# Where VectorE loads 32 block numbers into registers in a four-layer kernel

## The chip, the cores and the metric

The program runs on one core of a Trainium2 chip. The time is that of one launch in device microseconds (us); of several launches the median is given. The engines are TensorE (PE in the profile; PEld is its loading of weights), VectorE (DVE), ScalarE (ACT), GpSimd (POOL) and SyncE (SP), whose queue issues the large transfers. DVEq and the like are an engine's own instruction queue, which handles register instructions.

## The reference, cut to what matters

64 blocks of 32 tokens, each 512 wide, go through four residual layers in float32:

```python
x = x + L0_ffn(L0_cond(x, ...))   # long convolution, then a 512x512 product
x = x + L1_ffn(L1_cond(x, weight, adapter_ids))
x = x + L2_ffn(L2_cond(x, ...))   # experts, then attention over 128 slots
x = x + L3_ffn(L3_cond(x, ...))   # gating over the blocks, then a product

# the second layer (L1), where the change lies
c = einsum('bij,bkj->bik', x, weight[adapter_ids])   # one of 16 matrices for each block
gate, up = c @ dq(w1).T, c @ dq(w2).T                # 512 -> 1376, weights quantized to 16 levels
out = (silu(gate) * up) @ dq(w3).T                   # 1376 -> 512
```

## The kernel before, in words

The activations X stay on the chip, 128 rows by 4 chunks by 2048 tokens; a quarter (TW = 512 tokens, tb = 0 to 3) is the unit of most products. The tokens of one block stand side by side, S = 32 of them.

For the second layer the 64 blocks are sorted by their adapter. The tensor `order` holds, sorted place by sorted place, which block stands there. The layer is computed in sorted order, so that its result has to be added to X block by block: sorted place i of quarter tb goes to the 32 columns of block `order[tb*16 + i]`. An engine that does this needs the block's number in a register: `value_load` reads one number, and the address of the operand is formed from it (`bass.ds(b * S, S)`).

Each engine runs a program of its own in the order in which it is written, and waits for others on counting semaphores. The order around the change is written out by hand:

- The 44 up and gate products (TensorE `up`, ScalarE's SiLU at L752, VectorE's product `hidden`, L1549 to L1568) fill the slots H. After the last, VectorE has six small operations that prepare later layers (L1576 to L1582); `link` and its shorthands `tt` and `ts` (L1305 to L1315) make VectorE wait for the end of each before it goes on.
- The down projection (1376 to 512) takes two quarters at a time (p = 0, then 1) with seven products instead of eight, after Strassen and Winograd. TensorE (`step`, L988 to L1033) takes them in the order of `PRODUCTS`, "1263754", each for two halves of the outputs (o = 0, 1). Products 1 and 2 need no sum. Product 6 waits at L1006 for the sums S2 and T2, product 3 at L1009 for S4, product 7 at L1014 to L1018 for sums of products 1 and 2, for one copy and for T3, product 5 for U1.
- VectorE makes these sums (`mix`, L1595, its count is `d_mix`), in the order of L1657 to L1679: S1 and S2 from the weights, T1 and T2 (`sums1`), S4 in two parts, the sums of product 2 (`first_sums`), T4 (`sums4`), the weight difference A21, T3 (`sums3`), then `middle_sums`: u1 plus product 6, and u1 plus product 7. `last_sums` follows with products 5 and 3. Then come the same for p = 1.
- In `middle_sums`, between the part for product 6 and that for product 7, stands `load_places` (L1585 to L1587, called at L1636): 16 value loads for quarter 2 at p = 0, 16 for quarter 3 at p = 1.
- At the end of the stage VectorE adds quarters 2 and 3 to X in `add_back` (L1589 to L1592), 64 instructions that use these registers; GpSimd adds quarters 0 and 1 with loads of its own (L644 to L652). TensorE goes on with the third layer when both are done (L1074, L1075).

What the diff touches and what surrounds it on VectorE is, cut:

```python
L1582  link(V.tensor_copy(lim4[...], lim[...]))
L1654  dve.wait_ge(s["d_h"], TB * NH)
L1657  mix(S1, A21, A22, ALU.add)
L1659  mix(S2, S1, A11, ALU.subtract)
L1660  sums1(0)
       ...
L1667  middle_sums(0)
       ...
L1677  middle_sums(1)
```

Of the kernel before, what the change touches and what calls it, by code (L numbers as in the profile page):

```python
# [17 lines left out]
NB, S, D = 64, 32, 512  # L18
TOK = NB * S
DC = D // P  # L20
TB = 4
TW = TOK // TB
# [66 lines left out]
def build(nc, A, out):  # L89
    ctx = ExitStack()  # L90
    with ctx:
        def sb(name, shape, dt=f32):
            return ctx.enter_context(nc.sbuf_tensor(name, shape, dt))
# [80 lines left out]
        order = sb("order", [1, NB + ADAPT + 1 + NGR], i32)  # L174
# [269 lines left out]
        def done_step(p, kind, o):  # L444
            return NPROD * p + PRODUCTS.index((kind, o)) + 1
# [855 lines left out]
        def _(dve):  # L1301
# [3 lines left out]
            def link(ins):  # L1305

                count[0] += 1
                ins.then_inc(s["v_step"], 1)
                dve.wait_ge(s["v_step"], count[0])
# [218 lines left out]
            for n in range(TB * DC):  # L1528
                tb, oc = n // DC, n % DC
# [50 lines left out]
            link(V.tensor_copy(ilen[hi64, 0:1], lc_i[hi64, :]))  # L1580
            link(V.reciprocal(ilen[hi64, 1:2], ilen[hi64, 0:1]))
            link(V.tensor_copy(lim4[:, :].rearrange("p (a r) -> p a r", a=DC), lim[:, :].unsqueeze(1).to_broadcast([E, DC, RANK])))  # L1582
            places = {}

            def load_places(tb):  # L1585
                n = TW // S
                places[tb] = [dve.value_load(order[0:1, tb * n + i:tb * n + i + 1], min_val=0, max_val=NB - 1) for i in range(n)]  # L1587

            def add_back(tb, ocs, src):  # L1589
                for i, b in enumerate(places[tb]):  # L1590
                    dve.tensor_tensor(X[:, ocs, bass.ds(b * S, S)], X[:, ocs, bass.ds(b * S, S)],
                                      src[:, :, i * S:(i + 1) * S], ALU.add).then_inc(s["d_x2"], 1)  # L1592

            def mix(o, a, b, op):
                V.tensor_tensor(o, a, b, op).then_inc(s["d_mix"], 1)  # L1595
# [24 lines left out]
            def read(kind, o):  # L1620
                return ps[:, BANK1[kind] + o, :]
# [8 lines left out]
            def middle_sums(p):  # L1630

                for o in range(OH):
                    dve.wait_ge(s["p_down"], done_step(p, "6", o))
                    dve.wait_ge(s["d_mix"], MIX["C11", p, o])
                    mix(u1[o], u1[o], read("6", o), ALU.add)
                load_places(TB - 2 + p)  # L1636
                for o in range(OH):
                    dve.wait_ge(s["p_down"], done_step(p, "7", o))
                    dve.wait_ge(s["d_mix"], MIX["U1", p, o])
                    mix(fo[2 * p][:, OH + o, :], u1[o], read("7", o), ALU.add)  # L1640
# [24 lines left out]
            mix(A21, A11, A21, ALU.subtract)  # L1665
            sums3(0)
            middle_sums(0)  # L1667
            for o in range(OH):
                last_sums(0, o)
# [5 lines left out]
            first_sums(1)  # L1675
            sums4(1)
            middle_sums(1)  # L1677
            last_sums(1, 0)
            last_sums(1, 1)  # L1679
            dve.wait_ge(s["d_mix"], MIX_N)  # L1680
            dve.wait_ge(s["l_back"], 16 * TB)
            add_back(TB - 2, slice(0, DC), fo[2])
            add_back(TB - 1, slice(0, DC), fo[3])
            dve.wait_ge(s["d_x2"], NB // 2)
            for o in range(OH):
                dve.wait_ge(s["p_down"], done_step(1, "4", o))
                add_back(TB - 2, slice(OH + o, OH + o + 1), ps[:, BANK1["4"] + o:BANK1["4"] + o + 1, :])
# [157 lines left out]
            for n in range(TB * DC):  # L1845
                tb, oc = n // DC, n % DC
# [50 lines left out]
```

## Time and profile before

| | us |
|---|---|
| median of 3 runs | 920.82 |
| lowest and highest of them | 915.82, 922.36 |
| the profiled execution, its time | 922.36 |
| the profiled execution, its span | 920.5 |
| TensorE busy | 866.4 |
| VectorE busy | 632.6 |
| mean granted clock of TensorE | 0.992 |

The span runs from the first to the last instruction that the profile has; the time also holds what lies around it, here 1.9 us. Times in the rows are microseconds from the start of the span, unless marked ns. A float32 matmul stands as two records of TensorE, each with a weight load. In the rows a tensor has the name of the buffer in which it lies: S1 and S2 are in W2T, T1 and T2 in W1T, S4 in W2T and T, T3 in X, u1 in Yp.

### The profile page before, as it was taken

Reading aid. Unit: us, or ns where it says so; the run is one execution under the profiler, and the core shown is the slowest. Engines: PE = TensorE matmul, PEld = TensorE weight load, DVE = VectorE, ACT = ScalarE, POOL = GpSimd, SP = SyncE. Lnnn points to the kernel's source line nnn. Section 1 sums busy time; section 2 is a strip of 40 time slices with the busy share of each in tenths; the row PEclk is TensorE's granted clock in tenths of the full one; section 3 lists DMA queues with packets and bytes.
Section 4 is the critical chain, followed back from the end, with each engine's and each line's share of the span. In section 5 each row is a group of like instructions: output and inputs, shape, how many; then the busy total and the mean of one; then the engine's idle time right before and its main releaser. Section 6 shows DMA issues by size and latency. Waiting matters only on the chain.

```text
span 920.5 us, 10382 instructions
## 1 busy us (share of the span) xinstructions
PE 866.4 (94%) x3221; PEld 465.2 (51%) x3222; DVE 632.6 (69%) x985; ACT 388.6 (42%) x462; POOL 90.1 (10%) x128
## 2 busy tenths in 40 slices
PE   0299999999999999999999999999999999999998
PEld 0197448998444444444444444444445555454443
DVE  7889998887998988898998654342453254168444
ACT  2014647886777666776867410000012223250200
POOL 6100007900000000000000000003201011100000
PEclk9999999999999999999999999999999999999999
DMA  6864237561000000010000110032110000002022
GB/s 195 316 238 168 100 115 257 200 216 38 24 23 24 17 1 31 31 32 1 32 1 0 43 63 1 0 105 79 29 47 1 1 0 1 1 0 46 1 91 91
DMA packets 32953, 61.20 MB, mean 66 GB/s; under 512 B 5865, under 2 KB 8249, under 8 KB 31689
## 3 DMA queue, kind: packets, MB, share of 16 engines
q1 hardware_dynamic: 32200, 60.50, 19.1%
q0 software_dynamic: 704, 0.10, 0.2%
q8 instruction: 25, 0.41, 0.2%
q14 instruction: 24, 0.19, 0.1%
HBM read 51.07 MB, written 8.47 MB: 65 GB/s over the span
## 4 chain that ended last, share of the span: by engine, by line
PE 86%; DVE 11%; issue 1%; DMA 1%; ACT 1%; SPq 0%; ACTq 0%; POOL 0%; POOLq 0%; DVEq 0%
PE ps L863 83%; DVE acc L1468 2%; DVE T L1468 2%; PE ps L904 1%; PE ps L1178 1%; DVE W2T L1312 1%; DVE W2T L1318 1%; DVE W2T L1315 1%; DVE raw L1446 0%; DVE amax L1439 0%; DMA T<-kpad 0%; DVE W1T L1312 0%; DMA kpad<-W2T 0%; DMA W2T<-in_A_imag 0%; DVE W2T L1370 0%
## 5 line engine op out<-in xcount | busy, mean ns | idle before, releaser
L687 ACT ACTIVATE above<-raw,cst 128x1024 bf16<-128x1024 f32 (+2 forms) x225 | 271.7, 1231 | 123.0 <-DVE acc L1468 47.1
L863 PE MATMUL ps<-Yp,W3T 128*128 (+1 forms) x740 | 159.4, 370 | 3.0 <-DVE Yp L1481 1.6
L863 PE MATMUL ps<-Up,W2T 128*128 128x512 f32 (+1 forms) x404 | 160.6, 593 | 0.0
L1468 DVE SCALAR_TENSOR_TENSOR acc<-above,acc 128x1024 f32<-128x1024 bf16 (+2 forms) x112 | 148.2, 1323 | 17.8 <-ACT above L687 14.3
L863 PE MATMUL ps<-Up,W1T 128*128 128x512 f32 x344 | 157.2, 600 | 3.0 <-DVE Up L1567 1.9
L863 PEld LDWEIGHTS ps<-Yp,W3T 128*128 128x128 f32 x740 | 102.2, 191 | 54.8 <-issue 52.2
L1468 DVE SCALAR_TENSOR_TENSOR T<-above,T 128x1024 f32<-128x1024 bf16 (+1 forms) x84 | 114.3, 1360 | 15.4 <-ACT above L687 12.4
L863 PEld LDWEIGHTS ps<-Up,W2T 128*128 128x128 f32 (+1 forms) x404 | 66.5, 177 | 85.8 <-issue 85.8
L863 PEld LDWEIGHTS ps<-Up,W1T 128*128 128x128 f32 x344 | 64.8, 192 | 83.6 <-issue 77.6
L863 PE MATMUL ps<-X,W3T 128*128 128x512 f32 (+1 forms) x176 | 80.2, 610 | 0.0
L863 PE MATMUL ps<-W1T,W2T 128*128 128x512 f32 (+1 forms) x144 | 36.0, 436 | 34.0 <-DVE W2T L1411 34.0
L863 PE MATMUL ps<-X,W2T 128*128 128x512 f32 x140 | 61.3, 594 | 0.0
L863 PEld LDWEIGHTS ps<-X,W3T 128*128 128x128 f32 (+1 forms) x176 | 33.7, 195 | 45.5 <-issue 43.4
L1595 DVE TENSOR_TENSOR Yp<-Yp,ps 128x512 f32<-128x512 f32 x14 | 9.4, 687 | 63.1 <-PE ps L863 63.1
L650 POOL TENSOR_TENSOR X<-X,Yp x16 | 6.7, 452 | 448.8 <-issue 448.8
L863 PE MATMUL ps<-Up,W3T 128*128 128x256 f32 (+3 forms) x196 | 45.5, 388 | 0.0
L752 ACT ACTIVATE Yp<-ps 128x512 f32<-128x512 f32 x40 | 23.5, 589 | 48.6 <-PE ps L863 48.6
L863 PEld LDWEIGHTS ps<-W1T,W2T 128*128 128x128 f32 (+1 forms) x144 | 16.1, 162 | 52.8 <-DVE W2T L1411 33.7
L863 PEld LDWEIGHTS ps<-X,W2T 128*128 128x128 f32 x140 | 26.3, 190 | 31.8 <-issue 31.8
L863 PEld LDWEIGHTS ps<-Up,W3T 128*128 128x128 f32 (+1 forms) x196 | 30.9, 191 | 13.4 <-issue 12.5
L641 POOL COPY Yp<-X x44 | 34.5, 833 | 1.9 <-issue 1.9
L1729 DVE TENSOR_TENSOR Up<-Up,ps 128x512 f32<-128x512 f32 x4 | 2.8, 688 | 41.4 <-PE ps L1140 41.4
(327 smaller groups left out, 860.6 us busy)
## 6 DMA issues: line engine op xcount, KB each, us to landing
W3T<-in_wa SPq DMA_DIRECT2D x8, 1024.0 KB, 5.9
raw<-in_w SPq DMA_DIRECT2D x20, 256.0 KB, 3.1
W3T<-kpad SPq DMA_DIRECT2D x9, 512.0 KB, 3.9
Up<-in_xconv SPq DMA_DIRECT2D x4, 1024.0 KB, 11.4
X<-in_xT SPq DMA_DIRECT2D x1, 4096.0 KB, 23.3
W1T<-in_wa SPq DMA_DIRECT2D x4, 1024.0 KB, 6.2
xkeep<-X SPq DMA_DIRECT2D x4, 1024.0 KB, 4.5
X<-xkeep SPq DMA_DIRECT2D x4, 1024.0 KB, 9.0
```

Of the source, the lines that this page charges most:

```text
L641: pool.tensor_copy(Y[:, :, bass.ds(t * (4 * S) + i * S, S)], X[:, :, bass.ds(b * S, S)]).then_inc(s["g_xs"], 1)
L650: pool.tensor_tensor(X[:, :, bass.ds(b * S, S)], X[:, :, bass.ds(b * S, S)], fo[tb][:, :, bass.ds(t * (4 * S) + i * S, S)], ALU.add).then_ ...
L687: nc.scalar.activation(above[0:h, m % 2, 0:w], raw[0:h, u % 2, 0:w], ACT.Relu, scale=STEEP, bias=cst[0:h, C_BND + i:C_BND + i + 1]).then_i ...
L752: nc.scalar.activation(sg[n % 2][0:h, :], ps[0:h, n % 2, :], ACT.Silu).then_inc(s["a_silu"], 1)
L863: return nc.tensor.matmul(o, l, r, start=start, stop=stop, **kw)
L904: last = nc.tensor.transpose(dst, src, ident[0:h, 0:h])
L1178: last = nc.tensor.transpose(ps[:, BANKS_ST[t], c * P:(c + 1) * P], Y[:, c, tile(tb, t)], ident)
L1312: link(V.tensor_tensor(o, a, b, op))
L1315: link(V.tensor_scalar(o, a, x, y, op0, op1))
L1318: link(V.scalar_tensor_tensor(out=o, in0=a, scalar=x, in1=b, op0=op0, op1=op1))
L1468: V.scalar_tensor_tensor(out=ac, in0=src, scalar=float(STEPS[i]), in1=ac, op0=ALU.min, op1=ALU.add).then_inc(s["m_used"], 1)
L1595: V.tensor_tensor(o, a, b, op).then_inc(s["d_mix"], 1)
```

## The change

The loads of all 32 block numbers are made in one piece, where `places` is set up: after the six small operations and ahead of the first sum S1. They are taken out of `middle_sums`. `add_back` uses the same numbers from another list. Nothing else differs.

```diff
--- before.py
+++ after.py
@@ -1580,14 +1580,12 @@
             link(V.tensor_copy(ilen[hi64, 0:1], lc_i[hi64, :]))
             link(V.reciprocal(ilen[hi64, 1:2], ilen[hi64, 0:1]))
             link(V.tensor_copy(lim4[:, :].rearrange("p (a r) -> p a r", a=DC), lim[:, :].unsqueeze(1).to_broadcast([E, DC, RANK])))
-            places = {}
-
-            def load_places(tb):
-                n = TW // S
-                places[tb] = [dve.value_load(order[0:1, tb * n + i:tb * n + i + 1], min_val=0, max_val=NB - 1) for i in range(n)]
+            NS2 = TW // S
+            places = [[dve.value_load(order[0:1, tb * NS2 + i:tb * NS2 + i + 1], min_val=0, max_val=NB - 1) for i in range(NS2)]
+                      for tb in (TB - 2, TB - 1)]
 
             def add_back(tb, ocs, src):
-                for i, b in enumerate(places[tb]):
+                for i, b in enumerate(places[tb - (TB - 2)]):
                     dve.tensor_tensor(X[:, ocs, bass.ds(b * S, S)], X[:, ocs, bass.ds(b * S, S)],
                                       src[:, :, i * S:(i + 1) * S], ALU.add).then_inc(s["d_x2"], 1)
 
@@ -1633,7 +1631,6 @@
                     dve.wait_ge(s["p_down"], done_step(p, "6", o))
                     dve.wait_ge(s["d_mix"], MIX["C11", p, o])
                     mix(u1[o], u1[o], read("6", o), ALU.add)
-                load_places(TB - 2 + p)
                 for o in range(OH):
                     dve.wait_ge(s["p_down"], done_step(p, "7", o))
                     dve.wait_ge(s["d_mix"], MIX["U1", p, o])
```

## Rows read from the trace of the kernel before

The rows of a window (the last three of group 9) have these columns: the stretch and its length; busy time and number of instructions of TensorE, of its weight loads, of VectorE, ScalarE and GpSimd; TensorE's mean granted clock; the share of the DMA engines; GB/s.

**Rows 1.** The page: busy time (share) xinstructions; chain that ended last by engine.

```profile
PE 866.4 (94%) x3221; PEld 465.2 (51%) x3222; DVE 632.6 (69%) x985; ACT 388.6 (42%) x462; POOL 90.1 (10%) x128
...
PE 86%; DVE 11%; issue 1%; DMA 1%; ACT 1%; SPq 0%; ACTq 0%; POOL 0%; POOLq 0%; DVEq 0%
```

**Rows 2.** Chain in order of time, 500 to 720 us: start, length, what.

```profile
530.38 136.01 PE ps L863 x318
...
676.18 0.03 issue
```

**Rows 3.** Timeline of VectorE, its holes: start, length, form [idle before <-releaser].

```profile
580.22 0.69 DVE L1595 TENSOR_TENSOR Yp<-Yp,ps 128x512 f32<-128x512 f32 x1 [14.67 <-PE ps L863]
...
647.19 0.69 DVE L1595 TENSOR_TENSOR Yp<-Yp,ps 128x512 f32<-128x512 f32 x1 [14.77 <-PE ps L863]
```

**Rows 4.** L1587, duration ns min/median/max, first and last start: 560 to 575, 620 to 650.

```profile
L1587 DVEq TENSOR_LOAD <-order x16: 296/298/311, 564.8 to 574.0; - x16
L1587 DVEq FUSED_REGOPS  x16: 183/183/190, 565.1 to 574.3; - x16
L1587 DVEq SEQ_ASSERT  x16: 23/23/23, 565.3 to 574.5; - x16
...
L1587 DVEq TENSOR_LOAD <-order x16: 296/298/313, 631.7 to 641.3; - x16
...
L1587 DVEq SEQ_ASSERT  x16: 23/23/23, 632.3 to 641.8; - x16
```

**Rows 5.** L1531, the same view, the three loads of the first layer.

```profile
L1531 DVEq TENSOR_LOAD <-order x3: 304/306/557, 129.8 to 131.3; - x3
```

**Rows 6.** Timeline of VectorE, 532 to 570 us.

```profile
537.91 0.69 DVE L1560 TENSOR_TENSOR T<-Yp,ps 128x512 f32<-128x512 f32 x1 [7.38 <-ACT Yp L752]
...
539.68 0.22 DVE L1582 COPY lim<-lim 8x128 f32<-8x128 f32 x1
539.93 1.49 DVE L1595 TENSOR_TENSOR W2T<-W3T 128x1280 f32<-128x1280 f32 x1
...
542.87 3.09 DVE L1595 TENSOR_TENSOR W1T<-X,Yp 128x512 f32<-128x512 f32 x5
546.00 3.10 DVE L1595 TENSOR_TENSOR W1T<-X,W1T 128x512 f32<-128x512 f32 x5
...
549.89 0.68 DVE L1595 TENSOR_TENSOR T<-W3T,W2T 128x512 f32<-128x512 f32 x1
...
559.86 1.49 DVE L1595 TENSOR_TENSOR W3T<-W3T 128x1280 f32<-128x1280 f32 x1
561.26 3.10 DVE L1595 TENSOR_TENSOR X<-X 128x512 f32<-128x512 f32 x5
```

**Rows 7.** Timeline of weight loads: start of products 6, 3 and 7.

```profile
555.55 0.19 PEld L863 LDWEIGHTS ps<-W1T,W2T 128*128 128x128 f32 x1 [0.24 <-issue]
...
564.13 0.19 PEld L863 LDWEIGHTS ps<-X,W2T 128*128 128x128 f32 x1 [0.24 <-issue]
...
574.44 0.19 PEld L863 LDWEIGHTS ps<-X,W3T 96*128 96x128 f32 x1 [0.24 <-issue]
```

**Rows 8.** Timeline of GpSimd: the last additions of the stage.

```profile
653.44 1.69 POOL L650 TENSOR_TENSOR X<-X,Up  x4 [1.74 <-issue]
```

**Rows 9.** Groups at 47 to 48, 49 to 50; TensorE's timeline; windows (columns below).

```profile
L863 PE MATMUL ps<-Up,T 128*128 128x256 f32 x2 | 1.2, 688 | 0.0
...
L863 PE MATMUL ps<-Up,T 128*128 128x256 f32 x2 | 0.7, 407 | 0.0
...
42.38 7.87 PE L863 MATMUL ps<-Up,T 128*128 128x256 f32 x32 [4.07 <-DMA T<-kpad]
...
57.31 4.98 PE L863 MATMUL ps<-Up,T 128*128 128x256 f32 x32
...
676.00:680.00 4.00, 3.97 (x37) 2.19 (x36) 1.59 (x16) 1.37 (x4) 0.00 (x0) 0.57 0.61 232
870.00:878.00 8.00, 8.00 (x20) 3.29 (x19) 7.01 (x11) 0.00 (x0) 0.00 (x0) 0.57 0.18 68
84.00:86.00 2.00, 0.41 (x1) 0.30 (x2) 2.00 (x3) 0.83 (x1) 0.00 (x0) 1.00 0.28 66
```

## The prediction

> **What bounds the kernel now.** I read the busy shares and the chain that ended last first [rows 1]: TensorE is busy 94% of the span, and 86% of the chain is its own work. That is an average, so I looked next at the stage the change touches, the down projection, from 536 to 676 us. The chain in order of time [rows 2] has one piece of 136.01 us there, from 530.38 to 666.38, that is TensorE alone; the first thing that is not TensorE is 0.03 us of issue at 676.18. So between 530 and 676 us TensorE never waits, and every microsecond taken from it there is a microsecond of the end. VectorE on the other hand waits for TensorE in this stage, 14.67 us before its sum at 580.22 and 14.77 us before the one at 647.19 [rows 3]. These are the holes in which the kernel now does its loads: 16 between 564.8 and 574.5, 16 between 631.7 and 641.8 [rows 4].
>
> **What is removed.** The two groups of 16 loads between the sums of product 6 and of product 7. Each group lies wholly inside one of those holes [rows 3, 4]: the first ends 5.7 us ahead of the sum at 580.22, the second 5.4 us ahead of the one at 647.19, and both sums are released by TensorE, not by the loads. What is late next once the loads are gone is still TensorE. The gain is nothing; since TensorE has no wait in the whole stage, there is no stall that it could end. No instruction of the DMA queues or of GpSimd is moved, and the address arithmetic in add_back stays. Where 32 values are held at once is no difference either, as the 16 of the first group are still held when the second is loaded now.
>
> **What is added.** The same 32 loads in one piece, on VectorE's own queue, between the copy into lim4 (L1582) and the first weight sum S1. Behind them on the queue stand S1, S2, the five sums T1, the five T2, S4 and all that follows; who waits for these is TensorE, with product 6 for T2 (L1006) and with product 3 for S4. A load is three instructions of the queue [rows 4]: 298 ns, 183 ns and 23 ns, 0.504 us in all, but their starts lie further apart: (574.0 - 564.8)/15 = 0.61 us in the first group, (641.3 - 631.7)/15 = 0.64 us in the second. From first load to last assertion a group takes 9.7 us (564.8 to 574.5) and 10.1 us (631.7 to 641.8). I take the two groups as they stand, 19.8 us, and 0.1 us for the hand-over to S1: 19.9 us. The bounds: 32 x 0.504 = 16.1 us if the gaps went, and 32 x 0.75 = 24.0 us at the pace of VectorE's three loads in the first layer, whose starts lie (131.3 - 129.8)/2 = 0.75 us apart [rows 5]. I stay with the middle, since it is the same line on the same engine.
>
> Can they run beside other work? Ahead of them VectorE sat idle 7.38 us for ScalarE [rows 6]. But each of the six small operations L1576 to L1582 is followed by a wait for its own end, so the first load waits for the end of the copy at 539.68 + 0.22 = 539.90, where S1 now starts at 539.93 [rows 6]. The loads of today also started only when the wait ahead of them was met: 564.8, beside the second sum of product 6. So nothing hides them, and the block of sums moves from 539.93 to about 559.8.
>
> The Trainium skill puts it this way (Perfetto Trace Analysis, Sequencer Loop): an arithmetic instruction is pushed into a queue and waits there, while a control instruction is executed by the sequencer itself. That alone would let the sequencer reach the loads while the last product's SiLU was outstanding; the same page (Sequencer-only Instruction) has such an instruction wait for its semaphores ahead of its execution, by which the load's own wait would hold it. The first reading is the first rival below, the second is the forecast.
>
> **How much cover there is.** The sums VectorE does without waiting run from 539.93 to the end of T2 at 546.00 + 3.10 = 549.10 [rows 6]; TensorE starts product 6 with a weight load at 555.55 [rows 7]. So T2 is 6.45 us early today. With 19.9 us more it ends at 569.0, and TensorE, which will have finished product 2 at its old time (it needs no sum), waits 19.9 - 6.45 = 13.5 us. This is the new stall.
>
> Is there a second one? Behind T2 VectorE has S4, whose second part now ends at 549.89 + 0.68 = 550.57, the two sums of product 2, T4, the weight difference A21 and T3 [rows 6]. Moved by 19.9 us, S4 ends at 570.5. The rest now has no wait for TensorE in it: two sums of some 0.65 us, five for T4 like the five of T1 or T3 (3.1 us), A21 with 1.49 and T3 with 3.10 us make 9.0 us, so T3 ends near 579.5. Product 6 takes 555.55 to 564.13, 8.6 us, and product 3 until 574.44 [rows 7]; moved by 13.5 us they end at 577.6 and 587.9. Product 3 wants S4 (570.5), product 7 wants T3 (579.5, 8.4 us early), product 5 the sums of product 6, which follow T3 by 1.3 us. None waits. From there VectorE is back in its holes, and everything after, GpSimd's additions (the last four start at 653.44, and TensorE asks for them at 676.2 [rows 8, 2]) and the transfers among it, moves with TensorE. So the 13.5 us reach the end whole.
>
> **The clock.** TensorE will have done nothing for 13.5 us, and then starts dense work. What that costs is shown by three places [rows 9]. At 42.38 us, after 4.07 us idle and little before, matmuls of 128x256 still take 688 ns between 47 and 48 us, then 407 ns between 49 and 50 us. 32 matmuls take 7.87 us there, the same 32 of a later strip 4.98 us, so 2.9 us were lost. From 676 to 680 us, in a stretch of small matmuls, the granted clock is 0.57 on the mean: between its levels 1.00 (2.4 GHz) and 0.50 (1.2 GHz) that is 4 x 0.43/0.50 = 3.4 us at the low one. From 870 to 878 it is 0.57 again, 6.9 us. Half speed costs half the low time: 1.7 and 3.4 us. I take 2.6 us, the middle of 1.7 and 3.4 and near the 2.9 us of the case that is most alike; the bounds are 0 (between 84 and 86 us TensorE was busy only 0.41 of 2 us and the clock stayed at 1.00) and 3.4 us.
>
> The Trainium skill says the same of direction (TensorE: Matmul & The Clock Gate, Part 1): throttled is the default, activity releases it, and the penalty is the throttled time times one half. By a sum that knows only the waits the result would be 13.5 us; by this rule something comes on top, and the rows just read give its size.
>
> **Sum.** 13.5 + 2.6 = 16.1 us. The profiled execution took 922.36 us (span 920.5 and 1.9 around it), which makes 938.5; it is the slowest of the three shown, whose median is 920.82, so on the median's scale it is 936.9. I predict 937 us, 1.75% slower.
>
> **Rivals.**
> 1. *The loads run ahead of the sums' queue*, during VectorE's wait for ScalarE. For it: VectorE stood idle from 530.5 to 537.91 [rows 6]. Started at 530.6 the loads would end at 550.4, S1 would come 10.5 us late and TensorE 10.5 - 6.45 = 4.0 us late: 925 us. Started 4 us earlier still, at 526.5 or before, they would be hidden wholly by idle time and cover: 920.8 us, no change. Either way it isn't slower by 1%. Against: the wait behind each small operation. It decides if 32 loads delay S1 by less than 6.45 + 9.2 = 15.6 us. 6%.
> 2. *The loads are cheap in a row and the clock hardly falls*: 16.1 - 6.45 = 9.7 us, 930.5 us. For: the three pieces sum to only 0.504 us. Against: the gaps of 0.1 us are there within each group already [rows 4]. 5%.
> 3. *Slow loads*: each costs what the slowest one of the trace did, 557 ns instead of 298 [rows 5], so about 0.87 us with what stands around it, 28 us in all. TensorE then waits 28 - 6.45 = 21.6 us, and with 2.6 us of clock the time is 945 us. Against: all 32 loads of L1587 lie between 296 and 313 ns [rows 4]. 4%.
>
> That the removal gives something back (a shorter hole) I price at nothing, as worked out, and that the change does nothing at all lies in the first rival.
>
> **Chances.** Forecast 85%, its own range 932 to 941: 24.0 us of loads and 3.4 us of clock make 21 us, 941.8, and 16.1 us of loads with 2.6 us of clock make 12.3 us, 933.1, with the runs of one kernel spreading from 915.82 to 922.36. Rival 2 is within reach of the low end, so the range is 930 to 942. A measurement tells a change of about 1% (9.2 us) from none. Slower by over 1%: 94%; within 1%: 5%, the first rival nearly alone; faster by over 1%: 1%.
>
> **What would show it.** Right: the queue's loads on VectorE from about 540 to 560 us without a break, S1 at about 559.8, a wait of TensorE of 13 to 14 us until about 569 put down to VectorE's sum T2, a granted clock of 0.50 for some microseconds just after, no further wait of TensorE until 690, VectorE's two holes as long as now. Wrong: loads ahead of 539.9, a wait under 10 us, the clock at 1.00 after it, another wait at product 3 or 7, or a stage that shortens elsewhere.

## The result and the profile after

The changed kernel took 933.87 us (median of 4 runs, 932.97 to 934.77), the kernel before 919.56 us beside it (4 runs, 915.82 to 922.36): 14.3 us more, a ratio of 1.0158 with a 95% interval of 1.0118 to 1.0199. The profiled execution of the changed kernel took 933.23 us with a span of 931.5.

The page of the changed kernel, to be held against [rows 1]:

```profile
PE 864.3 (93%) x3221; PEld 464.0 (50%) x3222; DVE 632.3 (68%) x985; ACT 388.9 (42%) x462; POOL 89.1 (10%) x128
...
PE 82%; DVE 12%; DVEq 2%; issue 2%; DMA 1%; ACT 1%; SPq 0%; ACTq 0%; POOL 0%; POOLq 0%
```

TensorE has the same work and is busy 93 instead of 94% of the span; its part of the chain fell from 86 to 82%, and the missing part went to VectorE, its queue and issue. The view of waits, TensorE, 500 to 700 us (waited for, us in total, times, longest), which was empty before:

```profile
PE ps L863 <- DVE W1T L1593: 13.1, 1, 13.1
```

It is one wait of 13.1 us for one tensor: T2, in W1T. The loads (same columns as [rows 4]; L1584 is now their line):

```profile
L1584 DVEq TENSOR_LOAD <-order x32: 296/298/313, 537.8 to 557.1; - x32
L1584 DVEq FUSED_REGOPS  x32: 183/183/190, 538.2 to 557.5; - x32
L1584 DVEq SEQ_ASSERT  x32: 23/23/23, 538.4 to 557.7; - x32
```

All 32 stand in one piece: (557.1 - 537.8)/31 = 0.62 us from start to start, each with the same three pieces as before. Timeline of VectorE, to be held against [rows 3, 6]; this execution runs 2.1 us ahead of the one shown before when the stage begins (535.79 for 537.91):

```profile
535.79 0.69 DVE L1560 TENSOR_TENSOR T<-Yp,ps 128x512 f32<-128x512 f32 x1 [7.38 <-ACT Yp L752]
...
537.56 0.22 DVE L1582 COPY lim<-lim 8x128 f32<-8x128 f32 x1
557.86 1.49 DVE L1593 TENSOR_TENSOR W2T<-W3T 128x1280 f32<-128x1280 f32 x1 [20.09 <-issue]
...
563.93 3.10 DVE L1593 TENSOR_TENSOR W1T<-X,W1T 128x512 f32<-128x512 f32 x5
...
567.81 0.69 DVE L1593 TENSOR_TENSOR T<-W3T,W2T 128x512 f32<-128x512 f32 x1
...
574.02 3.10 DVE L1593 TENSOR_TENSOR X<-X 128x512 f32<-128x512 f32 x5
...
578.90 0.69 DVE L1593 TENSOR_TENSOR Yp<-Yp,ps 128x512 f32<-128x512 f32 x1 [1.19 <-PE ps L863]
594.36 0.69 DVE L1593 TENSOR_TENSOR Yp<-Yp,ps 128x512 f32<-128x512 f32 x1 [14.77 <-PE ps L863]
```

The lines to read are the second and the third: S1 starts 20.09 us after the copy into lim4 where it started 0.03 us after. The profile puts this on "issue", since a register instruction is no busy time. From S1 on, VectorE waits for nothing until the second sum of product 6 (578.90); the hole ahead of the sum at 594.36 is as long as it was. TensorE's timeline, product 6 in the kernel before, then products 1 and 2 and product 6 in the changed one:

```profile
555.97 8.75 PE L863 MATMUL ps<-W1T,W2T 128*128 128x512 f32 x20
...
534.96 19.05 PE L863 MATMUL ps<-Yp,W3T 128*128 128x512 f32 x44
567.08 11.78 PE L863 MATMUL ps<-W1T,W2T 128*128 128x512 f32 x20 [13.08 <-DVE W1T L1593]
```

The idle time is 13.08 us, and product 6 takes 11.78 us for 20 records, against 8.75 us before. The windows tell why (columns as in group 9 of the rows; the clock is the third from the right):

```profile
560.00:565.00 5.00, 0.00 (x0) 0.00 (x0) 4.97 (x8) 0.00 (x0) 0.00 (x0) 0.50 0.00 0
570.00:571.00 1.00, 1.00 (x3) 0.48 (x2) 1.00 (x3) 0.00 (x0) 0.00 (x0) 0.50 0.00 0
572.00:573.00 1.00, 1.00 (x2) 0.34 (x1) 1.00 (x3) 0.00 (x0) 0.00 (x0) 0.50 0.00 0
573.00:574.00 1.00, 1.00 (x4) 0.40 (x3) 1.00 (x1) 0.00 (x0) 0.00 (x0) 0.99 0.00 0
880.00:890.00 10.00, 9.20 (x34) 4.52 (x33) 6.50 (x10) 1.06 (x2) 0.00 (x0) 0.83 0.11 42
```

The granted clock has fallen to 0.50 by 560 us, while TensorE waits, and stays there until 573, 5.9 us into product 6; half of that time, 3.0 us, is what product 6 has over before. In the stage, then, the change costs 13.1 + 3.0 = 16.1 us. Counted from the start of the last product with SiLU to that of product 3 it is 16.3 us ((578.70 - 535.79) - (564.56 - 537.91)): the records of two matmuls overlap by 0.16 us where nothing is waited for, which the wait leaves out. The last line is a low stretch of another kind, to which the next section comes.

### The profile page after: what moved, and what is told of

Read it like the earlier page. It is cut to its first block, busy times and chain, and to the rows that moved or that the text cites. A ratio compares the mean times of both kernels' runs of the same rounds, so it can differ in the third digit from the quotient of the medians.

```text
span 931.5 us, 10381 instructions
## 1 busy us (share of the span) xinstructions
PE 864.3 (93%) x3221; PEld 464.0 (50%) x3222; DVE 632.3 (68%) x985; ACT 388.9 (42%) x462; POOL 89.1 (10%) x128
## 4 chain that ended last, share of the span: by engine, by line
PE 82%; DVE 12%; DVEq 2%; issue 2%; DMA 1%; ACT 1%; SPq 0%; ACTq 0%; POOL 0%; POOLq 0%
PE ps L863 80%; DVE acc L1468 2%; DVE T L1468 2%; DVEq L1584 2%; PE ps L904 1%; PE ps L1178 1%; DVE W2T L1312 1%; DVE W1T L1593 1%; DVE W2T L1318 1%; DVE W2T L1315 1%; DVE raw L1446 0%; DVE amax L1439 0%; DMA T<-kpad 0%; DVE W2T L1593 0%; DVE W1T L1312 0%
## 5 line engine op out<-in xcount | busy, mean ns | idle before, releaser
L1468 DVE SCALAR_TENSOR_TENSOR T<-above,T 128x1024 f32<-128x1024 bf16 (+1 forms) x84 | 114.3, 1361 | 15.4 <-ACT above L687 12.4
L863 PE MATMUL ps<-W1T,W2T 128*128 128x512 f32 (+1 forms) x144 | 39.1, 459 | 46.8 <-DVE W2T L1411 33.7
L863 PEld LDWEIGHTS ps<-Up,W3T 128*128 128x128 f32 (+1 forms) x196 | 30.9, 191 | 13.4 <-issue 12.5
```

The source lines that it names most:

```text
L863: return nc.tensor.matmul(o, l, r, start=start, stop=stop, **kw)
L1468: V.scalar_tensor_tensor(out=ac, in0=src, scalar=float(STEPS[i]), in1=ac, op0=ALU.min, op1=ALU.add).then_inc(s["m_used"], 1)
```

## Experiments

All are compared with the kernel before in the same series of runs. "Early" loads are those ahead of S1. The wait and the length of product 6 are of the profiled execution; "S1 late" is by how much more than 0.03 us it follows what stood ahead of it, or T2 where only T2 is moved.

| kernel | what differs | S1 late, us | TensorE waits, us | product 6, us | median over before, us | ratio, 95% interval |
|---|---|---|---|---|---|---|
| a1_after | the changed kernel again | 20.1 | 13.1 | 11.3 | 16.1 | 1.0164 [1.0119, 1.0209] |
| a4_early24 | 24 early | 15.2 | 8.2 | 10.7 | 10.9 | 1.0110 [1.0061, 1.0159] |
| a2_early16 | 16 early | 10.3 | 3.3 | 10.6 | 5.6 | 1.0046 [1.0024, 1.0069] |
| a3_early10 | 10 early | 6.6 | 0 | 8.75 | 2.3 | 1.0007 [0.9980, 1.0035] |
| b1_copies | no early load, 100 copies | 21.0 | 14.0 | 11.4 | 17.9 | 1.0200 [1.0168, 1.0233] |
| b2_fill | change, TensorE kept busy | 20.1 | 1.0 | 8.85 | 14.1 | 1.0160 [1.0131, 1.0190] |
| b3_one_hole | 32 in the first hole | 0 | 0 | 8.75 | 1.5 | 1.0008 [0.9986, 1.0030] |
| b4_silu | 22 in SiLU waits, 10 early | 6.2 | 0 | 8.75 | 1.3 | 1.0016 [0.9992, 1.0040] |
| c1_behind_S4 | 32 behind S4 | 0 | 0 | 8.75 | -0.4 | 0.9989 [0.9971, 1.0008] |
| d1_behind_silu | 32 ahead of L1576 | 19.4 | 12.4 | 11.4 | 17.9 | 1.0180 [1.0140, 1.0220] |
| d2_behind_T1 | 32 between T1 and T2 | 15.4 (T2) | 8.5 | 11.8 | 11.8 | 1.0114 [1.0072, 1.0156] |

The ratio is an estimate of its own and not the quotient of the two medians, so the last two columns can differ a little: for a3_early10 the quotient is 919.41/917.11 = 1.0025, within its interval. In b1_copies TensorE waits another 0.4 us for the sums into X, at the end of the stage.

**The changed kernel again.** No edit.

> The changed kernel once more, for a second profile of it. Theory (loads on VectorE's queue ahead of S1, less 6.45 us of cover, plus the low clock): the wait of TensorE for T2 is 13.1 us again, product 6 is 3 us longer than warm, the time is 14 to 16 us over before. The rival for the part that came back (the gain belongs to the new place and repeats): no low clock at 470, at product 7's end and at the fourth layer again, as in its first profile. If it is chance instead, such stretches stand elsewhere or in other number this time.

The wait is 13.07 us, product 6 takes 11.28 us, the time is 16.1 us over before. The expectation's question was what gave 5 us back in the first profile of the changed kernel, whose span is only 11.0 us longer for 16.1 us of cost. The windows with a low clock outside the stage, of the kernel before,

```profile
470.00:480.00 10.00, 8.92 (x17) 3.93 (x18) 8.74 (x8) 8.29 (x10) 0.00 (x0) 0.83 0.01 2
670.00:680.00 10.00, 9.97 (x57) 5.08 (x56) 5.99 (x48) 1.51 (x4) 0.00 (x0) 0.83 0.33 107
870.00:880.00 10.00, 10.00 (x25) 4.17 (x24) 7.98 (x12) 0.00 (x0) 0.00 (x0) 0.66 0.23 85
```

and of this second execution of the changed kernel,

```profile
470.00:480.00 10.00, 9.02 (x17) 3.91 (x18) 8.73 (x8) 8.30 (x10) 0.00 (x0) 0.83 0.01 2
880.00:890.00 10.00, 9.28 (x31) 4.33 (x30) 5.03 (x8) 1.06 (x2) 0.00 (x0) 0.73 0.03 9
890.00:900.00 10.00, 10.00 (x28) 4.13 (x27) 5.33 (x9) 0.00 (x0) 0.00 (x0) 0.93 0.26 100
```

(in its first there was only that of 880 to 890 us, shown above). A mean of 0.83 over 10 us is 3.4 us at half speed, so 1.7 us lost. Before lost (0.17 + 0.17 + 0.34) x 10 = 6.8 us, the first profile of the changed kernel 1.7, this one (0.17 + 0.27 + 0.07) x 10 = 5.1. Take from each span the wait, what product 6 has over 8.75 us, and this loss: 920.5 - 6.8 = 913.7; 931.5 - 13.1 - 3.0 - 1.7 = 913.7; 934.4 - 13.1 - 2.5 - 5.1 = 913.7. So nothing else was changed, as far as three profiles can say. These stretches come and go from execution to execution: the runs of the kernel before alone, in the same series, reach from a span of 913.5 us at a mean clock of 1.000 to 919.9 us at 0.992, and b4_silu and c1_behind_S4, in which TensorE doesn't wait in the stage either, had only one of 1.7 us, and their spans are 914.4 and 914.9, 6 us under the one shown of the kernel before; in medians they can't be told from it. The chance reading fits; what sets off such a stretch stays open.

**How many loads.** `load_places(k)` here loads the next k numbers; the old places keep the rest of them. The edit, cut:

```diff
+            NS2, EARLY = TW // S, 16          # 10 and 24 in the two others
...
+            load_places(EARLY)
...
-                load_places(TB - 2 + p)
+                load_places(max(0, NS2 * (p + 1) - max(EARLY, NS2 * p)))
```

> Sixteen loads ahead of S1, the other sixteen in the second hole. Theory: 16 x 0.61 us = 9.8 us and 0.1 us ahead of S1, TensorE waits 9.9 - 6.45 = 3.5 us, with 0 to 3 us for the clock: 3.5 to 6.5 us over before. Rival (the cost follows the number of loads taken together, without cover): half of 14.3, about 7 us. Rival (register loads in this place cost nothing up to the depth of the queue): no change.

> Ten loads ahead of S1, six in the first hole, sixteen in the second. Theory: 6.2 us ahead of S1 is less than the 6.45 us by which T2 is early, so TensorE doesn't wait and the time is that of before, within 1 us. Rival (no cover, cost in proportion): 10/32 of 14.3, 4.5 us more.

> Twenty-four loads ahead of S1, eight in the second hole. Theory: 24 x 0.61 + 0.1 = 14.8 us (15.1 with one longer gap), TensorE waits 8.4 us, and the clock costs 2 to 3 us more: 10.5 to 11.5 us over before. Rival in proportion: 10.7 us; this one doesn't tell them apart, it puts a fourth point on the line of waits (0, 3.5, 8.4, 13.1).

S1 with ten early loads, in VectorE's timeline:

```profile
545.93 1.49 DVE L1600 TENSOR_TENSOR W2T<-W3T 128x1280 f32<-128x1280 f32 x1 [6.64 <-issue]
```

Product 6 with sixteen and with twenty-four of them, in TensorE's:

```profile
558.22 10.55 PE L863 MATMUL ps<-W1T,W2T 128*128 128x512 f32 x20 [3.29 <-DVE W1T L1600]
```

```profile
561.25 10.71 PE L863 MATMUL ps<-W1T,W2T 128*128 128x512 f32 x20 [8.18 <-DVE W1T L1600]
```

6.64, 10.30, 15.20 and 20.09 us for 10, 16, 24 and 32 loads is a straight line of 0.61 us for each. The waits 3.29, 8.18 and 13.08 are on a line too, each 7.0 us under the delay; with ten loads the delay is under 7.0 and TensorE doesn't wait. Ten loads cost nothing that the runs can tell (the interval ends at 1.0035), where a cost in proportion would be 4.5 us (1.0049). That rival is out.

**Time, or loads?**

```diff
+            for _ in range(100):
+                link(V.tensor_copy(lan[:, :], lan_i[:, :]))
```

> The loads stay in the two holes; ahead of S1 stand 100 small copies of VectorE (lan from lan_i, 0.17 us each and about 0.03 us between), 20 us in all, with the same values each time. Theory: it is only the time ahead of S1 that counts, so TensorE waits 20 - 6.45 = 13.5 us and the clock costs 3 us, as in the changed kernel. Rival (register loads do something of their own, to fetching or to the queue): less than 10 us over before.

```profile
537.46 20.92 DVE L1584 CAST lan<-lan_i 128x16 f32<-128x16 int32 x100
```

20.92 us of copies (VectorE's timeline) put S1 20.96 us late and give a wait of 13.97 us, 7.0 under it again. It is the time ahead of S1 that counts, whatever fills it.

**The clock.** In the changed kernel, ahead of product 6's wait:

```diff
+                    if p == 0 and o == 0:
+                        pe.wait_ge(s["d_h"], TB * NH)
+                        for k in range(14):
+                            mm(ps[:, BANK1["6"], :], ident, W3T[:, KH + k % KH, :], True, True)
```

> The changed kernel, with 14 matmuls (28 records, 12.0 us) by TensorE in the time in which it waited for T2; they write a bank that product 6 starts anew, and their result is not used. Theory: T2 comes at the same time, so product 6 starts when it did, but the clock stays at 1.00 and product 6 takes 8.75 instead of 11.78 us: 3.0 us less than the changed kernel, 11 to 13 us over before. Rival (the 3 us are something else than the clock, as reads of T1 and T2 beside VectorE's sums): no difference to the changed kernel.

```profile
552.48 12.18 PE L863 MATMUL ps<-W3T,cst 128*128 128x512 f32 x28
565.71 8.85 PE L863 MATMUL ps<-W1T,W2T 128*128 128x512 f32 x20 [1.05 <-DVE W1T L1597]
...
560.00:570.00 10.00, 8.95 (x21) 3.72 (x20) 9.96 (x17) 0.00 (x0) 0.00 (x0) 1.00 0.00 0
```

(TensorE's timeline: the added matmuls, then product 6. The last line is the window that holds most of product 6.) T2 comes as late as ever, but the granted clock is 1.00 and product 6 takes 8.85 us and not 11.8. The span is 927.9, 3.6 us under the first of the changed kernel; in medians it is 14.1 us over before where the changed kernel has 16.1, two differences whose intervals overlap. The 3.0 us are the clock's by the length of product 6; the medians agree and alone would not show it.

**Other places for all 32.** First both groups in the first hole, in `middle_sums`:

```diff
-                load_places(TB - 2 + p)
+                if p == 0:
+                    load_places(TB - 2)
+                    load_places(TB - 1)
```

> All 32 loads in one piece in the first hole, between the sums of products 6 and 7 at p = 0. They run from 564.8 to about 584.5 us, 4.3 us over the hole; the sum of product 7 (o = 0) moves from 580.22 to 584.6, but product 5 wants only sums of product 6, and product 4 wants these sums at 593.3. Theory: no wait of TensorE, the time of before within 1 us. Rival (making them in one piece is what costs, wherever it stands): 4 to 14 us more.

```profile
563.33 1.28 DVE L1595 TENSOR_TENSOR Yp<-Yp,ps 128x512 f32<-128x512 f32 x2
583.51 0.69 DVE L1595 TENSOR_TENSOR Yp<-Yp,ps 128x512 f32<-128x512 f32 x1 [18.90 <-issue]
584.42 0.69 DVE L1595 TENSOR_TENSOR Yp<-Yp,ps 128x512 f32<-128x512 f32 x1 [0.23 <-PE ps L863]
```

The loads overrun the hole by some 4 us: the sum of product 7 is put down to issue (18.90 us), but the next two wait for TensorE again, and TensorE waits nowhere. One piece isn't what costs.

Then eleven ahead of each of the last two products with SiLU, and ten early:

```diff
             for n in range(TB * NH):
...
+                if n >= TB * NH - 2:
+                    load_places(11)
                 hidden(n)
...
+            load_places(10)
...
-                load_places(TB - 2 + p)
```

> Eleven loads ahead of each of the last two products with SiLU, where VectorE waits 6.11 and 7.38 us for ScalarE, and ten ahead of S1 (6.2 us, under the cover of 6.45). Theory: the loads run as soon as the queue reaches them, since they have no wait of their own there; 11 x 0.61 = 6.7 us fits both waits within 0.6 us, and TensorE waits nowhere: time of before within 1 us, although all 32 loads stand ahead of S1. Rival (loads ahead of the sums cost 0.61 us each wherever they stand): 13 us more.

```profile
519.39 0.69 DVE L1560 TENSOR_TENSOR Up<-Yp,ps 128x512 f32<-128x512 f32 x1 [0.64 <-ACT Yp L752]
526.58 0.69 DVE L1560 TENSOR_TENSOR T<-Yp,ps 128x512 f32<-128x512 f32 x1 [6.50 <-PE ps L904]
534.25 0.69 DVE L1560 TENSOR_TENSOR T<-Yp,ps 128x512 f32<-128x512 f32 x1 [6.99 <-ACT Yp L752]
...
542.51 1.49 DVE L1601 TENSOR_TENSOR W2T<-W3T 128x1280 f32<-128x1280 f32 x1 [6.27 <-issue]
```

The idle times of 6.50 and 6.99 us ahead of the second and third line now hold eleven loads each (the first load of all starts at 519.4), and the 6.27 us of the last the other ten, under the 7.0 us of cover. TensorE doesn't wait, and the time is that of before. In this kernel no load is left in the two holes, and it isn't faster for that: the removal is worth nothing.

**Behind S4, and a miss of mine.**

```diff
-                load_places(TB - 2 + p)
...
             mix(S4b, A12[:, KH - 2:, :], S2[:, KH - 2:, :], ALU.subtract)
+            load_places(TB - 2)
+            load_places(TB - 1)
```

> All 32 loads in one piece, but behind S4, ahead of the sums of product 2. Product 6 and product 3 then find T2 and S4 at their old times, and the next thing that TensorE wants of VectorE is T3, for product 7 at 574.4. S4 ends at 550.6, the loads at 570.5, the two sums of product 2, T4, A21 and T3 take 9.0 us more, so T3 ends at 579.5. Theory (each sum has the cover of its own product): TensorE waits about 5 us, at product 7 instead of product 6, with 0 to 3 us of clock: 5 to 8 us over before. Rival (the place ahead of the sums costs 13 us whichever sum comes next): 13 us or more. Rival (only T2 is critical): no change.

I had a wait of 5 us at product 7; there is none. The loads, VectorE's timeline, and the weight load of product 7 that is the first to need T3:

```profile
L1587 DVEq TENSOR_LOAD <-order x32: 296/298/311, 542.8 to 562.1; - x32
```

```profile
542.77 3.10 DVE L1595 TENSOR_TENSOR W1T<-X,W1T 128x512 f32<-128x512 f32 x5
...
546.66 0.69 DVE L1595 TENSOR_TENSOR T<-W3T,W2T 128x512 f32<-128x512 f32 x1
562.79 1.28 DVE L1595 TENSOR_TENSOR Yp<-Yp,ps 128x512 f32<-128x512 f32 x2 [15.44 <-issue]
...
568.40 3.10 DVE L1595 TENSOR_TENSOR X<-X 128x512 f32<-128x512 f32 x5
```

```profile
572.07 0.19 PEld L863 LDWEIGHTS ps<-X,W3T 128*128 128x128 f32 x1 [0.24 <-issue]
```

The first load starts at 542.8, with the first T2 (542.77), and not behind S4b, which ends at 546.66 + 0.69. So the queue had set down the five T2 and the two parts of S4 and went on to the loads while they were being computed: 4.5 us of the loads lie beside sums. T3 ends at 571.50 in place of the 576 that I had in this execution's scale. Product 7 begins at 571.21 with a matmul that needs no T3 (L1014, L1015 ask for it only behind that one); the first that does loads its weights at 572.07, so T3 is met with 0.6 us to spare. My expectation took 574.44 us of the kernel before for that moment, 0.85 us too early, and left the overlap out. The time is that of the third reading in it, that only T2 is critical, and with so little to spare this run doesn't refute that reading: no run here makes T3 late.

That asked again what holds the loads behind the copy into lim4: its wait, as the prediction had it, or any instruction. Two more kernels tell them apart. In the first, the changed kernel has its loads moved up (their old lines are left out below):

```diff
                 hidden(n)
+            load_places(TB - 2)
+            load_places(TB - 1)
             dve.wait_ge(s["l_sml"], NSML)
```

> All 32 loads in one piece directly behind the last product with SiLU, ahead of the six small operations. Theory after c1_behind_S4 (an instruction whose semaphore has not come stops the queue behind it, one whose semaphores are met is set down and the loads pass it): the loads start when that product does, at 537.9 in the scale of before, run beside its 0.69 us, and S1 comes about 19.2 us later than before, so TensorE waits 12.7 to 13.0 us. Rival 1 of the prediction (the loads pass an instruction that still waits for ScalarE): they start up to 7.4 us earlier, and TensorE waits 6 us or less.

```profile
L1579 DVEq TENSOR_LOAD <-order x32: 296/298/311, 537.5 to 556.8; - x32
```

```profile
537.47 0.69 DVE L1560 TENSOR_TENSOR T<-Yp,ps 128x512 f32<-128x512 f32 x1 [7.38 <-ACT Yp L752]
557.44 0.17 DVE L1584 CAST lan<-lan_i 128x16 f32<-128x16 int32 x1 [19.28 <-issue]
```

(Loads; VectorE's timeline.) Nothing with a wait stands between the loads and the last product with SiLU, whose start they share, 537.5. They didn't use the 7.38 us for which it waited; the trace has the wait for ScalarE in that product itself, not in an instruction ahead of it. TensorE waits 12.4 us. So an instruction whose semaphore was outstanding held the loads behind it; the first rival of the prediction is out, and not only for the reason given there. (The wait and product 6 make 15.1 us here, yet the medians lie 17.9 us apart: three of its four runs, the profiled one among them, have a mean clock of 0.986, and the profiled one has 5.1 us of low stretches elsewhere.)

In the second, within `sums1`:

```diff
+                if p == 0:
+                    load_places(TB - 2)
+                    load_places(TB - 1)
                 dve.wait_ge(s["d_mix"], MIX["T1", p])
...
-                load_places(TB - 2 + p)
```

> All 32 loads in one piece behind the five sums T1, ahead of the five T2. Theory after c1_behind_S4 (the loads pass instructions whose semaphores are met): they start when S2 starts, at 541.5 in the scale of before, since S2 waits for S1 and the five T1 wait for nothing; they run beside S2 and T1, 4.6 us, end at 561.3, and T2 comes 15.3 us later than before: TensorE waits 15.3 - 6.45 = 8.9 us, 9 to 12 us over before with the clock. Rival (the loads begin when the work ahead of them has ended, the first theory's reading): they start at 546.0, T2 comes 19.9 us later, and TensorE waits 13.4 us.

```profile
L1587 DVEq TENSOR_LOAD <-order x32: 296/298/312, 541.6 to 561.0; - x32
```

```profile
541.60 1.49 DVE L1595 TENSOR_TENSOR W2T<-W2T,W3T 128x1280 f32<-128x1280 f32 x1
543.01 3.09 DVE L1595 TENSOR_TENSOR W1T<-X,Yp 128x512 f32<-128x512 f32 x5
561.57 3.10 DVE L1595 TENSOR_TENSOR W1T<-X,W1T 128x512 f32<-128x512 f32 x5 [15.47 <-issue]
```

The loads start with S2 at 541.6, beside which they run, and beside T1; T2 follows 15.47 us late, and TensorE waits 8.5 us, not the 13.4 of the reading in which they begin when the work ahead has ended. The new theory said 8.9, of 6.45 us of cover; with 7.0 it would be 8.4.

## Why the prediction was right, and where its sizes were off

- *The removal gains nothing*: right. b4_silu has both holes empty of loads and ties with before.
- *The loads ahead of S1 take 19.9 us*: 20.09 measured, and nothing hides them. Right.
- *What holds them*: the prediction named the wait behind each small operation. For the changed kernel that is right: the trace has the wait for the copy into lim4 in the first load, which starts at 537.8, when that copy ends (537.56 + 0.22). It is not the whole reason, since d1_behind_silu has the loads ahead of these waits and they are held all the same, by the SiLU product's own outstanding wait, whereas c1 and d2 show that instructions whose waits are met don't hold them. The Trainium skill (Perfetto Trace Analysis, Sequencer Loop) has an arithmetic instruction pushed into a queue, where it waits for its semaphores, while a control instruction is executed by the sequencer. The seven sums in c1, beside which the loads ran, agree with that. In d1 the loads would have started by it while the SiLU product waited 7.38 us; they didn't, and the measurement decides.
- *Cover of 6.45 us, wait of 13.5*: against the wait in the profile the cover is 7.0 us, as three waits and the copies show, and the wait 13.1. The term was mis-sized by 0.5 us, because I took the start of product 6's first weight load as the moment it would be missed, while the wait shown counts from the end of product 2's last matmul. From start to start, product 6 is 13.2 us late ((567.08 - 535.79) - (555.97 - 537.91)).
- *No second wait*: right. T3 ended at 577.12, which with the 2.1 us of this execution is 579.2 against the forecast 579.5, and product 7 didn't wait.
- *Clock, 2.6 us between 0 and 3.4*: 3.0 us, 5.9 us at 0.50, and 2.5 us in the second profile, one on either side of the forecast. But the case that the prediction called most alike, 2.9 us lost after 42.38 us, isn't shown to be the clock's. The view of windows gives a granted clock of 1.00 there, with the DMA engines at 0.94:

```profile
45.00:50.00 5.00, 5.00 (x24) 4.59 (x23) 4.39 (x19) 0.00 (x0) 0.00 (x0) 1.00 0.94 347
```

  The record of the clock begins only at 48.27 us, between the slow matmuls (688 ns) and the fast ones (407 ns), so what slowed them stays open. The two windows at 0.57, and now this stage, are what carries the term.
- *Sum of 16.1 us, 937 us*: the two terms measured make 16.1 us, in which their errors cancel: the wait was 0.4 us too long, the clock 0.4 us too short. That the sum comes out to the decimal is luck. The median of the first comparison was 14.3 us up, that of the second 16.1. The 933.87 us lie 3.1 us under the forecast and inside the likeliest case's own range; 1.3 us of that is the median of the kernel before, 920.82 us in the prediction and 919.56 beside the changed one, and the rest fits the low stretches elsewhere, 0 to 6.8 us in a profiled execution, which also spread the kernel before over 915.3 to 922.4 us. The prediction added its sum to a median and had no term for them.
- *Rivals*: run-ahead, cheap loads and slow loads are all out: the loads stand 0.61 to 0.62 us apart in every kernel that makes all 32 in one piece.

No version here beats the kernel before. Its TensorE has no wait in this stage, and c1_behind_S4 and b4_silu only tie with it.

## What to carry to other kernels

Price register loads as time on the engine's queue, and ask of a new place for them not whether the engine is idle on average but by how much the next thing behind them is early: here ten fit in 7.0 us of cover for nothing, and each of the other 22 cost about 0.6 us of the whole kernel. Put them behind work whose semaphores are already met and they run beside it, as in c1_behind_S4; put them where their own wait is met last, ahead of the first sum of a chain, and they run beside nothing. If the wait that results is one of TensorE in a dense stage, add what its clock costs when it comes back, 1.8 to 3.0 us here.

## What the runs showed of the hardware that I had not expected

- VectorE's queue runs register loads beside arithmetic already set down: 32 loads started 4.5 us ahead of the end of the seven sums ahead of them. An instruction with an outstanding semaphore kept it from doing so, for 7.38 us in d1_behind_silu, the one run that shows it.
- A wait of only 3.3 us (a2_early16) was followed by a product 6 of 10.6 us for 8.75. Its windows, columns as before:

```profile
550.00:560.00 10.00, 6.71 (x15) 2.72 (x14) 9.93 (x15) 0.00 (x0) 0.00 (x0) 0.94 0.00 0
560.00:570.00 10.00, 10.00 (x22) 4.34 (x21) 9.49 (x15) 0.00 (x0) 0.00 (x0) 0.88 0.00 0
```

  (0.06 + 0.12) x 10 = 1.8 us lost, and the clock is still at 1.00 when product 6 starts at 558.2: it falls at 558.9, with matmuls running again. The excess of product 6 over 8.75 us is 1.8 us after a wait of 3.3, 2.0 after 8.2, 3.0 after 8.5, 2.7 after 12.4, 2.5 and 3.0 after 13.1 and 2.6 after 14.0. It doesn't follow the length of the wait; it is about half of the low time that falls into product 6 (3.4 us here, 5.9 us in the changed kernel).
- Kernels that agree to 1 us in everything but the clock differ by 6 us in their spans (914.4, 914.9, 919.6, 919.9, 920.5) by one to three short stretches at half speed whose number and place change from execution to execution. A single profile compared with a single profile would have made the change 11.0 us.
